# Twelve groups of edges counted early for the first tile: six ahead of the projections, two between them, four behind

### What is the reference?

```python
edge_index = jnp.stack([src, dst])
x = x + _L0_gnn_ref(_layernorm(x, axis=-1), edge_index, W_l, b_l, W_r, gamma, beta)
x = x + _L0_ffn_ref(_layernorm(x, axis=-1)[None], ...)[0]

# in _L0_gnn_ref
summed = jax.ops.segment_sum(x[src], dst, num_segments=n)
cnt = jax.ops.segment_sum(jnp.ones((src.shape[0],), x.dtype), dst, num_segments=n)
aggr = summed / jnp.maximum(cnt, 1.0)[:, None]
h = aggr @ W_l.T + b_l + x @ W_r.T
```

### What was edited?

Twelve groups, 0 to 11, are always counted for the first tile, in straight code with fixed slots. Groups 0 to 5 are counted ahead of the projections, group 6 in step 3 and group 7 in step 6 of the projections, groups 8 to 11 behind them. The first tile's loop then starts at group 12 at the latest (`from_end` is capped for tile 0), and its banks are not cleared again. A group whose edges lie outside the tile would add nothing, as its one-hot rows of `dst` are zero there. The turned edges, the meeting transposes, the bounds and the gate means share bank 5, since banks 0 to 2 now hold counts; the meeting work moves to steps 2 to 7, the gate means to step 8 behind `meets`.

```diff
+EARLY = 12
+EARLY_AT = {3: 6, 6: 7}
# TensorE
+            def count_early(g):
+
+                pe.wait_ge(s_oh, g + 1)
+                slot = (g + 1) % RING
+                for i in range(G):
+                    for k, (c0, cn) in enumerate(A_COLS):
+                        last = nc.tensor.matmul(ab[k][0:TT, 0:cn], oh_dst[:, slot, i, :], oh_src[:, slot, i, c0:c0 + cn],
+                                                start=False, stop=True, skip_group_check=True)
+                last.then_inc(s_ohused, 1)
+
+            pe.wait_ge(s_const, 6)
+            clear_counts()
+            for g in range(RING + 2):
+                count_early(g)
             pe.wait_ge(s_id, 1)
             for t in range(NT + 1):
                 if t < NT:
                     turn_x(t)
                 if t >= 1:
                     project_y(t - 1)
-                if t == 5:
+                if t == 1:
                     turn_edges()
+                if t == 4:
+                    turn_meeting()
+                if t == 6:
+                    turn_bounds()
+                if t == 8:
+                    pe.wait_ge(s_meets, 3)
                     gate_means()
-                if t == 7:
-                    turn_meeting()
-                if t == 9:
-                    turn_bounds()
-
-            pe.wait_ge(s_const, 6)
-            pe.wait_ge(s_meets, 3)
+                if t in EARLY_AT:
+                    count_early(EARLY_AT[t])
+
+            for g in range(2 * RING, EARLY):
+                count_early(g)
             filled = pe.alloc_register("pe_filled")
-            pe.reg_mov(filled, 1)
+            pe.reg_mov(filled, 1 + EARLY)
# VectorE
+            def one_hots_early(g):
+
+                slot = (g + 1) % RING
+                if g >= RING:
+                    dve.wait_ge(s_ohused, g + 1)
+                for i in range(G):
+                    nc.vector.tensor_scalar(oh_src[:, slot, i, 0:N], iota[:, :], edge[:, 0, i, g:g + 1], None,
+                                            ALU.is_equal)
+                    last = nc.vector.tensor_scalar(oh_dst[:, slot, i, :], iota[:, 0:TT], edge[:, 1, i, g:g + 1], None,
+                                                   ALU.is_equal)
+                last.then_inc(s_oh, 1)
+
+            dve.sem_inc(s_ohused, RING)
             dve.wait_ge(s_edges, 32)
             nc.vector.tensor_copy(edge[:, :, :, 0:NG], edge_i[:, :, :, :]).then_inc(s_edge, 1)
+            dve.wait_ge(s_edge, 1)
+            dve.wait_ge(s_const, 4)
+            for g in range(RING):
+                one_hots_early(g)
+            for t in range(NB - 1):
+                row_stats(t)
+            for g in range(RING, RING + 2):
+                one_hots_early(g)
+            row_stats(NB - 1)
+            row_moments(0)
             normalise(0)
             for t in range(NT + 1):
                 if t < NT:
...
                 if t == 3:
                     normalise(1)
-                if t == 6:
+                if t in EARLY_AT:
+                    one_hots_early(EARLY_AT[t])
+                if t == 2:
                     meetings()
+                if t == 5:
+                    dve.wait_ge(s_turnmeet, 1)
+                    nc.vector.tensor_reduce(meet_c[:, :], banks[5][0:2 * NT, MEET_C:MEET_C + NG], AX.X,
+                                            ALU.max).then_inc(s_meetv, 1)
                 if t == 7:
+                    bounds()
+                if t == 9:
                     gate_halves()
...
+            for g in range(2 * RING, EARLY):
+                one_hots_early(g)
```

More of the change, by code:

```diff
@@ L26 @@
 NEST = 16
+EARLY = 12
+MEET_C, BOUND_C, MEAN_C = G * TT, G * TT + NG, G * TT + NG + 2 * NT
+EARLY_AT = {3: 6, 6: 7}
 RING = 4
@@ L261, in program @@
         met = sb("met", [1, NT], F32, gnn)
+        from_end = sb("from_end", [1, NT], F32, gnn)
         zrow = sb("zrow", [1, 640], F16, gnn)
@@ L1263, in turn_edges @@
                 for i in range(G):
-                    last = nc.tensor.transpose(banks[0][0:NG, i * TT:(i + 1) * TT], edge[:, 1, i, 0:NG],
+                    last = nc.tensor.transpose(banks[5][0:NG, i * TT:(i + 1) * TT], edge[:, 1, i, 0:NG],
                                                ident[0:TT, 0:TT])
@@ L1269, in turn_meeting @@
                 pe.wait_ge(s_meetv, 1)
-                nc.tensor.transpose(banks[1][0:2 * NT, 0:NG], meet_v[:, :, :].rearrange("p k t -> p (k t)"),
+                nc.tensor.transpose(banks[5][0:2 * NT, MEET_C:MEET_C + NG], meet_v[:, :, :].rearrange("p k t -> p (k t)"),
                                     ident[0:NG, 0:NG]).then_inc(s_turnmeet, 1)
@@ L1274, in turn_bounds @@
                 pe.wait_ge(s_meetv, 2)
-                nc.tensor.transpose(banks[2][0:1, 0:2 * NT], meet_c[:, :],
+                nc.tensor.transpose(banks[5][0:1, BOUND_C:BOUND_C + 2 * NT], meet_c[:, :],
                                     ident[0:2 * NT, 0:2 * NT]).then_inc(s_turnmeet, 1)
@@ L1280, in gate_means @@
                 for c in range(KC):
-                    last = nc.tensor.matmul(banks[5][:, 0:NE], mean_d[:, :], gate_t[:, c, :], start=(c == 0),
+                    last = nc.tensor.matmul(banks[5][:, MEAN_C:MEAN_C + NE], mean_d[:, :], gate_t[:, c, :], start=(c == 0),
                                             stop=(c == KC - 1))
@@ L1305, in project_y, with clear_counts @@
                 last.then_inc(s_y1, 1)
+            def clear_counts():
+                for k, (c0, cn) in enumerate(A_COLS):
+                    nc.tensor.matmul(ab[k][0:TT, 0:cn], zrow[0:1, 0:TT], zrow[0:1, 0:cn], start=True, stop=True,
+                                     skip_group_check=True)
+            def count_early(g):
+                pe.wait_ge(s_oh, g + 1)
+                slot = (g + 1) % RING
+                for i in range(G):
+                    for k, (c0, cn) in enumerate(A_COLS):
+                        last = nc.tensor.matmul(ab[k][0:TT, 0:cn], oh_dst[:, slot, i, :], oh_src[:, slot, i, c0:c0 + cn],
[5 more added lines that the diff above has]
+                count_early(g)
             pe.wait_ge(s_id, 1)
@@ L1312, in _, with count_rows @@
                     project_y(t - 1)
-                if t == 5:
+                if t == 1:
                     turn_edges()
-                    gate_means()
-                if t == 7:
-                    turn_meeting()
-                if t == 9:
-                    turn_bounds()
-            pe.wait_ge(s_const, 6)
-            pe.wait_ge(s_meets, 3)
+                if t == 4:
[4 more added lines that the diff above has]
+                    pe.wait_ge(s_meets, 3)
+                    gate_means()
+                if t in EARLY_AT:
+                    count_early(EARLY_AT[t])
+            for g in range(2 * RING, EARLY):
+                count_early(g)
             filled = pe.alloc_register("pe_filled")
-            pe.reg_mov(filled, 1)
-            def count_rows(t):
+            pe.reg_mov(filled, 1 + EARLY)
+            def count_rows(t, fresh=True):
                 met_by = nc.tensor.value_load(meets[0:1, 2, bass.ds(t, 1)], min_val=0, max_val=NG)
[L1329 to L1332, removed]
+                if fresh is True:
+                    pe.wait_ge(s_acopy, t + 1)
+                    clear_counts()
+                else:
+                    with nc.tensor.If(t > 0):
+                        pe.wait_ge(s_acopy, t + 1)
+                        clear_counts()
                 def group(block, j):
@@ L1387, in _ @@
             with nc.tensor.Fori(0, 2) as t:
-                count_rows(t)
+                count_rows(t, False)
             turn_rows(0)
@@ L2016, in meetings @@
                 dve.wait_ge(s_edgeT, 1)
-                seen = banks[0][0:NG, 0:G * TT]
+                seen = banks[5][0:NG, 0:G * TT]
                 nc.vector.tensor_reduce(reach[:, 0:1], seen, AX.X, ALU.max).then_inc(s_reach, 1)
@@ L2029, in meetings, with bounds @@
                 dve.sem_inc(s_meetv, 1)
+            def bounds():
+                dve.wait_ge(s_turnmeet, 2)
+                link(nc.vector.tensor_copy(from_end[:, :], banks[5][0:1, BOUND_C:BOUND_C + NT]))
+                link(nc.vector.tensor_scalar(from_end[:, 0:1], from_end[:, 0:1], float(NG - EARLY), None, ALU.min))
+                ends = banks[5][0:1, BOUND_C + NT:BOUND_C + 2 * NT]
+                nc.vector.tensor_scalar(meets[:, 0, :], from_end[:, :], -1.0, float(NG), ALU.mult,
+                                        ALU.add).then_inc(s_meets, 1)
+                nc.vector.tensor_copy(meets[:, 1, :], ends).then_inc(s_meets, 1)
+                link(nc.vector.tensor_scalar(met[:, :], from_end[:, :], float(-NG), None, ALU.add))
+                link(nc.vector.tensor_tensor(met[:, :], ends, met[:, :], ALU.add))
+                nc.vector.tensor_scalar(meets[:, 2, :], met[:, :], 0.0, None, ALU.max).then_inc(s_meets, 1)
             def gate_halves():
@@ L2033, in gate_halves @@
```

(24 more changed lines are left out.)

### What did one profiled run look like?

One profiled execution on the slowest core, in us unless ns is written; L12 is line 12 of the kernel. 1 busy time (PEld: TensorE's weight loads), 2 busy tenths in 40 slices (PEclk: granted clock), 3 DMA queues, 4 the chain that ended last, 5 costly groups with the idle time before them and its releaser, 6 DMA issues.

```text
span 1180.5 us, 24797 instructions
## 1 busy us (share of the span) xinstructions
PE 963.5 (82%) x7212; PEld 566.1 (48%) x7213; DVE 708.9 (60%) x1659; ACT 514.6 (44%) x996; POOL 499.4 (42%) x455
## 2 busy tenths in 40 slices
PE   3898788999963877788778698898988889887775
PEld 2555565788822334334344344554545445433433
DVE  4597533544176677657667566565647448748743
ACT  2300211322162456345563535767768842436531
POOL 2101432454265853313442024666658752307531
PEclk9988898999985977899859799999999999999997
DMA  5492000000155631430105310000000042210011
GB/s 166 107 272 70 2 2 3 0 0 1 31 185 159 190 113 37 172 113 23 51 19 198 123 54 19 2 1 2 2 2 2 20 156 91 86 38 2 1 35 37
DMA packets 34883, 76.36 MB, mean 65 GB/s; under 512 B 8204, under 2 KB 8502, under 8 KB 34475
## 3 DMA queue, kind: packets, MB, share of 16 engines
q1 hardware_dynamic: 26122, 55.91, 15.3%
q0 software_dynamic: 8320, 16.49, 4.4%
q10 hardware_dynamic: 288, 2.10, 0.5%
HBM read 49.06 MB, written 26.70 MB: 64 GB/s over the span
## 4 chain that ended last, share of the span: by engine, by line
PE 60%; issue 12%; DVE 11%; ACT 8%; POOL 5%; DMA 1%; SPq 1%; ACTq 1%; DVEq 1%; POOLq 0%
PE bank L1499 14%; PE bank L1341 9%; PE bank L1381 6%; PE bank L1540 4%; PE bank L1728 4%; POOL p_lo L790 3%; PE bank L1375 2%; PE bank L1635 2%; PE bank L1303 2%; PE bank L1585 2%; ACT p_all L1081 2%; PE bank L1617 2%; DVE mx L2576 2%; PE bank L1619 1%; DVE mx L2420 1%
## 5 line engine op out<-in xcount | busy, mean ns | idle before, releaser
L790 POOL TENSOR_TENSOR p_lo<-p_all,p_hi 128x512 f16<-128x512 f32 (+2 forms) x240 | 257.1, 1088 | 222.0 <-ACT p_all L1081 221.1
L2105 DVE TENSOR_SCALAR oh_src<-iota,edge 125x1250 f16 x178 | 103.5, 582 | 101.8 <-PE bank L1341 99.3
L1078 ACT ACTIVATE p_hi<-bank 128x512 f16<-128x512 f32 (+2 forms) x240 | 132.3, 551 | 43.1 <-PE bank L1769 27.9
L1081 ACT ACTIVATE p_all<-bank 128x512 f32<-128x512 f32 (+2 forms) x240 | 131.8, 549 | 4.6 <-POOL p_lo L790 4.4
L2420 DVE TENSOR_REDUCE mx<-bank 128x1 f32<-128x512 f32 x144 | 89.5, 656 | 40.4 <-PE bank L1585 40.1
L1341 PE MATMUL bank<-oh_src,oh_dst 125*125 x534 | 110.5, 362 | 3.1 <-DVE oh_dst L2107 2.0
L1341 PEld LDWEIGHTS bank<-oh_src,oh_dst 125*125 x534 | 71.3, 145 | 42.1 <-issue 20.7
L1728 PE MATMUL bank<-hT,w 128*128 128x512 f16 x288 | 77.9, 407 | 16.4 <-DVE halves L2537 6.9
L1635 PE MATMUL bank<-v_hi,p_hi 128*128 128x65 f16 x832 | 68.4, 200 | 26.0 <-ACT p_hi L1078 24.5
L1635 PEld LDWEIGHTS bank<-v_hi,p_hi 128*128 128x128 f16 x832 | 50.3, 100 | 81.0 <-ACT p_hi L1078 52.0
L1635 PE MATMUL bank<-v_hi,p_lo 128*128 128x65 f16 x832 | 67.7, 199 | 17.8 <-POOL p_lo L790 15.3
(11 more groups left out here) (335 smaller groups left out, 2022.5 us busy)
## 6 DMA issues: line engine op xcount, KB each, us to landing
w_stage<-in_ew_dram SPq DMA_DIRECT2D x40, 512.0 KB, 5.0
lists<-zeros SPq DMA_DIRECT2D x1, 10340.0 KB
x_in<-lists SPq DMA_DIRECT2D x15, 517.0 KB, 7.5
x_mem<-lists SPq DMA_DIRECT2D x3, 1024.0 KB, 6.1
x_mem<-lists SPq DMA_DIRECT2D x1, 2560.0 KB, 10.6
out_dram<-x_mem SPq DMA_DIRECT2D x10, 250.0 KB
table<-rows SPq DMA_DIRECT2D x5, 449.8 KB
big<-in_x_dram SPq DMA_DIRECT2D x10, 224.0 KB
```

The costliest lines, as they stand in the source:

```text
L790: nc.gpsimd.tensor_tensor(p_lo[:, b % NPB, 0:cn], p_all[:, b % NP32, 0:cn], p_hi[:, b % NPB, 0:cn], ALU.subtract).then_inc(s_lo, 1)
L1078: nc.scalar.activation(p_hi[:, b % NPB, 0:cn], stb[b % 2][:, 0:cn], ACT.Exp).then_inc(s_exp, 1)
L1081: nc.scalar.activation(p_all[:, b % NP32, 0:cn], stb[b % 2][:, 0:cn], ACT.Exp).then_inc(s_all, 1)
L2105: nc.vector.tensor_scalar(oh_src[:, bass.ds(slot, 1), i, 0:N].rearrange("p a n -> p (a n)"), iota[:, :], edge[:, 0, i, bass.ds(g, 1)], Non ...
```

### What were the times without the change?

| what | before |
|---|---|
| time, median of 3 (lowest to highest) | 1174.0 us (1167.98 to 1193.85) |
| profiled execution, its time | 1182.2 us |
| profiled execution, its span | 1180.5 us |
| granted TensorE clock, mean | 0.91 |
| TensorE matmuls busy | 963.5 us (82%) |
| VectorE busy | 708.9 us (60%) |
| ScalarE busy | 514.6 us (44%) |
| GpSimd busy | 499.4 us (42%) |
| counting matmuls (534) | 110.5 us busy |
| TensorE busy, 0 to 20 us | 0.28 us |
| TensorE busy, 20 to 60 us | 34.58 us |
| TensorE busy, 60 to 100 us | 33.96 us |

### Did it help?

The edit cost 5.6% of the run time.

| | before | after |
|---|---|---|
| time, median (lowest to highest), 4 runs each | 1174.08 us (1167.98 to 1193.85) | 1238.87 us (1233.73 to 1247.61) |
| ratio to before, 95% interval | | 1.0557 (1.0504 to 1.0611) |
| profiled execution, its span | 1180.5 us | 1239.7 us |
| granted TensorE clock, mean | 0.91 | 0.893 |
| counting matmuls | 534 | 534 (72 early, 462 in the loops) |

The account below looks back on a forecast made before the run. TensorE was taken as the limit up to 300 us. The terms -16.0 + 5.3 - 2.8 - 1.1 - 0.6 + 5.0 + 3.9 gave -6.3 us, hence 1168 us, range 1158 to 1179 us.

Parts of the forecast that it names:

- the last one: From the head to the kernel's end: TensorE stays the limit up to 300 us, so most of the 6.3 us arrives.
- The sum for the head: In the first hundred microseconds: savings in counting less the added waits between the projections, together -6.3 us.
- The idle start: Before TensorE's first work at 19.72 us: six groups of counting fit into the idle time at no cost.
- Groups 6 and 7: Between the projections: TensorE waits for normalising and one-hots, then counts, costing about 5.0 us and 3.9 us.
- The saving in the first tile: Behind the projections: twelve groups out 16.0 us, four paid again 5.3, inner loop skipped 2.8, shorter gap 1.1.
- the gap ahead of the closing matmul: After tile 0's last group: most of 2.54 us saved, as the groups left never enter the inner loop.

### Why was the prediction wrong?

**The time, and the main cause.** Predicted were 1168 us, a gain of 6 us; the change took 1238.87 us against 1174.08. The main cause of the slowdown is where TensorE's code for the loop over pairs of tiles comes to lie in its program, not what the change computes. The early counts put 152 instructions ahead of this loop. From then on its code (1,888 instructions, 118 KB by the listing) is loaded anew in every pass, and TensorE stands still for some 3 us at a time at the branches. The kernel before, with 152 instructions that compute nothing put ahead of TensorE's code and nothing else changed, took 1224.43 us against 1173.39, 51 us more; the changed kernel with 104 such instructions there, which put the loop at the old place modulo 256 instructions, took 1185.52 us, 53 us less. In the first the instruction packets of TensorE's queue over four tiles rose from 0 to 18, in the second they fell from 18 to 0. From tile 2's closing matmul to tile 9's the changed kernel took 190.4 us with its loop at the new place and 133.6 with it moved back.

**The step that failed** is the last one: the prediction added up a gain of 6.3 us in the head and carried it to the end, as TensorE stays the limit up to 300 us. It gave no term to the loops behind the head, as the diff doesn't edit them. The stretch from tile 2's closing matmul to the gate sums grew from 155.0 to 202.1 us, by 47.0 us. The sum for the head failed too: the first tile ended 10.3 us later and not 6.3 us earlier. With TensorE's loop moved back into place the change was still 12 us (0.9%) slower, and with no group counted between the projections besides, it was level with the kernel before (1180.32 against 1175.55 us, ratio 1.0021 with an interval of 0.9977 to 1.0064). No variant showed a gain.

**VectorE's loop moved too.** The early one-hots put 50 instructions ahead of VectorE's loop over the tiles, and the prediction has no term for it. It accounts for the 7.3 us between the closing matmuls of tile 0 and tile 2: the changed kernel took 47.7 us there and the kernel before 40.4. The kernel before with 50 instructions that compute nothing put ahead of VectorE's code took 48.0 us, with 152 put ahead of TensorE's alone 39.7, and the changed kernel with both loops moved back 39.5. With VectorE's loop at its new place TensorE waited 5.01 us for the one-hots of tile 1. It isn't a loss for the whole: where TensorE's loop was in place, tile 2's closing matmul to tile 9's took 133.6 to 136.1 us in the four kernels with VectorE's loop at the new place, and 144.8 and 143.5 us in the two with it at the old one. Why they are shorter stays open.

**The idle start.** The prediction took the time before 19.72 us as free for six groups. It isn't: the edges, though issued first, are there only at 8.08 us, a one-hot row took 4.05 instead of 0.25 us beside GpSimd's weight subtraction, and on VectorE the one-hots of groups 4 and 5 stand ahead of the last row statistics that the projections need. The projections began at 25.28 us. With TensorE's loop in place and all twelve groups counted behind the projections the kernel took 1178.88 us, with six ahead of them and six behind 1180.32 us, no difference within the intervals.

**Groups 6 and 7.** These two are counted between the projections, and TensorE waits for each. The mechanism was right and the size too small: predicted were 5.0 + 3.9 = 8.9 us later projections, and with TensorE's loop in place taking both out moved the end of the projections by 14.8 us, from 75.0 to 60.2 us. The missing terms are the clock (after 5.07 us of idle TensorE the granted clock was at its lower level, 1.2 GHz: the count took 2.35 instead of 1.25 us, the next four matmuls 1.89 instead of 1.03) and the ports (a one-hot row of group 7 took 2.62 us beside GpSimd's second subtraction, instead of 0.54). At the end of the kernel the two groups cost less: 1185.52 us with them there and 1180.32 without, 1.0086 and 1.0021 times the kernel before.

**The saving in the first tile.** From the last projection to the closing matmul of tile 0 the changed kernel took 33.9 us (75.4 to 109.3) instead of 43.1 (55.9 to 99.0), 9.2 us less, where the prediction's terms came to 14.6. The eighteen counts in it took their 1.3 us each, and TensorE stood idle for 2.64 us behind the projections, where 4.9 were foreseen. But the gap ahead of the closing matmul, most of which was to vanish with the inner loop, grew from 2.54 to 7.27 us, and with no counts between the projections and TensorE's loop in place to 8.70. In this gap the DMA engines are busy with 10.3 MB of zeros written to memory: they were nearly full from 98 to 109 us in the changed kernel, while the old kernel's gap, at 96.5 to 99.0 us, fell into the end of the write. The write starts later too, at 59.3 us instead of 46.8, as it waits for the second weights' low half. The branches past the groups that a tile doesn't meet took 2.0 us (after) and 3.2 us (before) at tile 2, where the DMA engines are idle, and 6.5 to 8.7 us at tile 0 in all five kernels with the early counts, where they are not. That the code of the branch target waits behind these writes is argued from this and not shown, as no run moves the write.

### What carries over to other kernels?

Where a loop has a large body (118 KB here), count its instructions and the blocks that it spans at its place in the program, and watch the packets of the instruction queues in the steady stretch: none in TensorE's queue before and 18 after was the sign here that code put elsewhere in the program had cost the loop its place. Test it with never-run code ahead of the loop, in both directions, before judging a change by its data flow. Idle time of an engine at the start is free only if its supplier's order, its ports and the transfers it needs are free too, and a pause of 5 us was paid twice here, the second time by the clock.

### What did the runs show of the hardware?

- Moving a TensorE loop of 118 KB by 152 instructions put the end of a stage of 155 us off by 41 us (294.5 to 335.8 us) without one more computation.
- The first passes through that loop have gaps too, with packets in TensorE's queue: 4.34 us at tile 3's closing matmul and 2.65 at tile 4's in the kernel before. In the changed kernel with TensorE's loop moved back tile 2 to tile 9 took 133.6 us (156.8 to 290.4), less than the 144.8 us of before (139.5 to 284.3), which won back part of what its head had lost.
- A VectorE loop whose code is reloaded (19 packets in queue 14 over four tiles) cost 7.6 us up to tile 2, where TensorE had to wait for it, and nothing measurable over tiles 6 to 9, where it ran ahead through a ring of four slots.
- A one-hot row of 125 x 125 took 4.05 us beside GpSimd's subtraction of 4.39 us, 16 times its 0.25 us.
